# VectorE, not GpSimd, adds x to the copied sums; language rows, transposes and corrections change their places

## The diff under test

GpSimd's additions go to VectorE: four ahead of `gates(1)`, two before layer 1's gated rows are split, two after. The cast of the iota and the comparison with the language ids move from ahead of `gates(0)` to behind the split of m2b, and the ids are loaded ahead of x. TensorE's transposes of layer 0 move ahead of p4(0), all corrections ahead of p5(1), and the transposes of layer 1 and lora1 are set in another order. Two banks of `BANK_T` and `CORRECTIONS` change, and ScalarE's order follows.

```diff
@@ -44,9 +44,9 @@
 BANK_B = (5, 6, 0, 1, 7)
 BANK_SMALL = (2, 3, 4)
 BANK_C22, BANK_C12, BANK_C11, BANK_C21 = (5, 1), (6, 2), (7, 3), (0, 4)
-BANK_T = (3, 4, 4, 4)
-
-CORRECTIONS = [(3, 0, 3), (4, 3, 6), (3, 6, 8)]
+BANK_T = (3, 4, 4, 3)
+
+CORRECTIONS = [(2, 0, 3), (3, 3, 6), (4, 6, 8)]
 BANK_LAST = 5
 Q = HT // 2
 
@@ -165,10 +165,9 @@
                 sp.dma_start(s1[:, k, a:b], s1_d[k, :, a:b]).then_inc(in_s1[n], 16)
             sp.dma_start(m2b, m2b_d).then_inc(in_m2b, 16)
             sp.dma_start(m1[:], m1_d).then_inc(in_m1, 16)
+            sp.dma_start(ids[:], ids_d).then_inc(in_ids, 16)
             for h in range(HALVES):
                 sp.dma_start(xt[:, h], xt_d[h]).then_inc(in_x[h], 16)
-                if h == 0:
-                    sp.dma_start(ids[:], ids_d).then_inc(in_ids, 16)
             sp.dma_start(b2[:], b2_d).then_inc(in_b2, 16)
             sp.dma_start(bias[:], bias_d).then_inc(in_bias, 16)
             for n, (_, h, j, _, a, b) in enumerate(FINALS):
@@ -183,25 +182,6 @@
             pool.wait_ge(ident_set, 1)
             nc.gpsimd.affine_select(out=ident[:], in_=ident[:], compare_op=ALU.not_equal, fill=1.0, base=0,
                                     pattern=[[-1, P]], channel_multiplier=1).then_inc(ident_set, 1)
-
-            def add_term(u, term, h, j):
-                n = 4 * u + TERMS[term]
-                pool.wait_ge(term_out, n + 1)
-                nc.gpsimd.tensor_tensor(result[:, h, j, :], result[:, h, j, :], terms[:, n, :],
-                                        ALU.add).then_inc(x_plus, 1)
-
-
-            pool.wait_ge(x_hi, 4)
-            pool.wait_ge(x_lo, 4)
-            pool.wait_ge(s_sum, 4)
-            add_term(0, "P1", 0, 0)
-            add_term(0, "P5", 1, 2)
-            add_term(0, "P6", 0, 2)
-            add_term(0, "P7", 1, 0)
-            add_term(1, "P1", 0, 1)
-            add_term(1, "P5", 1, 3)
-            add_term(1, "P6", 0, 3)
-            add_term(1, "P7", 1, 1)
 
         @block.scalar
         def _(act):
@@ -291,13 +271,13 @@
             copy_term(0, "P6", BANK_C22[0])
             exponential(0)
             copy_term(0, "P7", BANK_C22[0])
+            hi_gated(0, 0)
+            hi_gated(0, 1)
             copy_term(1, "P1", BANK_C22[1])
             copy_term(1, "P5", BANK_C12[1])
-            hi_gated(0, 0)
-            hi_gated(0, 1)
+            exponential(1)
             copy_term(1, "P6", BANK_C22[1])
             copy_term(1, "P7", BANK_C22[1])
-            exponential(1)
             hi_gated(1, 0)
             hi_gated(1, 1)
 
@@ -394,6 +374,11 @@
                 dve.wait_ge(g_hi, n + 1)
                 lo(gt_l[layer][:, h, :], ps[:, BANK_T[n], :], gt_h[layer][:, h, :]).then_inc(g_lo, 1)
 
+            def add_term(u, term, h, j):
+                n = 4 * u + TERMS[term]
+                dve.wait_ge(term_out, n + 1)
+                add(result[:, h, j, :], result[:, h, j, :], terms[:, n, :]).then_inc(x_plus, 1)
+
             def finish(n):
                 u, h, j, bank, a, b = FINALS[n]
                 dve.wait_ge(x_plus, 4 * u + 4)
@@ -413,6 +398,11 @@
             for k in range(0, KC, 2):
                 dve.wait_ge(m2b_hi, k // 2 + 1)
                 lo(m2b_l[:, k:k + 2, :], m2b[:, k:k + 2, :], m2b_h[:, k:k + 2, :]).then_inc(m2b_lo, 1)
+            dve.wait_ge(iota_set, 1)
+            then(nc.vector.tensor_copy(iota[:], iota_i[:]))
+            dve.wait_ge(in_ids, 16)
+            then(nc.vector.tensor_tensor(lang[:], ids[:].unsqueeze(2).to_broadcast([P, NB, E]),
+                                         iota[:].unsqueeze(1).to_broadcast([P, NB, E]), ALU.is_equal))
             for d in range(NS):
                 lo_a(d)
             dve.wait_ge(in_m1, 16)
@@ -454,20 +444,23 @@
             lo_t(3)
             lo_s(4, 4)
             lo_t(4)
-            dve.wait_ge(iota_set, 1)
-            then(nc.vector.tensor_copy(iota[:], iota_i[:]))
-            dve.wait_ge(in_ids, 16)
-            then(nc.vector.tensor_tensor(lang[:], ids[:].unsqueeze(2).to_broadcast([P, NB, E]),
-                                         iota[:].unsqueeze(1).to_broadcast([P, NB, E]), ALU.is_equal))
             gates(0)
             lo_gated(0, 0)
             lo_gated(0, 1)
             dve.wait_ge(in_b2, 16)
             dve.wait_ge(b2_hi, 1)
             lo(b2_l[:], b2[:], b2_h[:]).then_inc(b2_lo, 1)
+            add_term(0, "P1", 0, 0)
+            add_term(0, "P5", 1, 2)
+            add_term(0, "P6", 0, 2)
+            add_term(0, "P7", 1, 0)
             gates(1)
+            add_term(1, "P1", 0, 1)
+            add_term(1, "P5", 1, 3)
             lo_gated(1, 0)
             lo_gated(1, 1)
+            add_term(1, "P6", 0, 3)
+            add_term(1, "P7", 1, 1)
             dve.wait_ge(in_bias, 16)
             for n in range(len(FINALS)):
                 finish(n)
@@ -630,37 +623,34 @@
             p3(0)
             p7(0)
             p2(0)
-            p4(0, BANK_C21[0])
-
-
-            p1(1)
             pe.wait_ge(small_out, NB)
-            p5(1)
             pe.wait_ge(ident_set, 2)
             transposes(0, 0)
             transposes(0, 1)
+            p4(0, BANK_C21[0])
+
+
+            p1(1)
+            pe.wait_ge(g_lo, 2)
+            for n in range(len(CORRECTIONS)):
+                corrections(n)
+            pe.wait_ge(corr_added, 1)
+            p5(1)
             p6(1)
-            pe.wait_ge(g_lo, 2)
-            corrections(0)
-            corrections(1)
-            pe.wait_ge(corr_added, 1)
-            corrections(2)
             p3(1)
             p7(1)
-            for n in range(4):
+            lora1(0)
+            lora1(1)
+            pe.wait_ge(corr_added, 3)
+            transposes(1, 0)
+            transposes(1, 1)
+            for n in (2, 3, 4, 6):
                 lora1(n)
-            pe.wait_ge(corr_added, 3)
+            pe.wait_ge(g_lo, 4)
             p2(1)
-            transposes(1, 0)
-            for n in (4, 5, 6):
-                lora1(n)
-            pe.wait_ge(g_lo, 3)
-            transposes(1, 1)
+            lora1(5)
             pe.wait_ge(b2_lo, 1)
-            lora2(0)
-            lora2(1)
-            pe.wait_ge(g_lo, 4)
-            for n in range(2, 7):
+            for n in range(7):
                 lora2(n)
             for n in (7, 8):
                 u, _, _, bank, a, b = FINALS[n]
```

## What the kernel has to compute

```python
# x (8, 128, 512); one language id per block of 128 tokens; 8 experts of rank 16
def layer(x, W, Wr, A, B, language=None, b=0):      # twice, top 2 of 8 experts
    base = x @ W.T + b
    logits = x @ Wr.T
    if language is not None:                        # the first layer alone
        logits = logits + one_hot(language) * 5.0
    weights, chosen = top_k(logits, 2); weights = softmax(weights)
    gates = sum(one_hot(chosen) * weights)
    h = einsum('btd,erd->bter', x, A)
    return base + 2.0 * einsum('bter,bte,eor->bto', h, gates, B)

out = x + layer(layer(x, W1, Wr1, A1, B1, ids), W2, Wr2, A2, B2, b=b2)
```

## Where the time went without the edit

| | |
|---|---|
| time, median of 3 | 75.33 us (75.15 to 75.74) |
| the profiled execution's own time, its span | 75.17 us, 73.4 us |
| busy TensorE | 69.1 us (94% of the span) |
| busy VectorE | 54.2 us (74%) |
| busy ScalarE | 31.9 us (44%) |
| busy GpSimd | 11.7 us (16%) |
| granted TensorE clock | 1.0 |
| GpSimd's eight additions, 128x512 | 10.9 us, mean 1371 ns |
| chain that ended last, share of TensorE | 85% |
| VectorE, language rows: start of the cast, start of the comparison, start of the logits behind it | 37.33, 38.66, 39.96 us |

### Its profile

The page is one execution under the profiler, slowest core; times in us unless marked ns, Lnnn a source line. Parts: engine busy times, 40 slices in busy tenths (PEclk is TensorE's granted clock), DMA queues, the critical chain, the costliest instruction groups (busy, mean ns, idle before and its releaser), DMA issues.

```text
span 73.4 us, 1131 instructions
## 1 busy us (share of the span) xinstructions
PE 69.1 (94%) x407; PEld 60.3 (82%) x407; DVE 54.2 (74%) x124; ACT 31.9 (44%) x57; POOL 11.7 (16%) x15
## 2 busy tenths in 40 slices
PE   5979999999999999999999999998999999999950
PEld 2259999999999999999888888868988888688940
DVE  0073599179999999999999998556794963499630
ACT  6166592689989990983733030563003021300000
POOL 4000000000000000000089460686003300000000
DMA  1999999950000000000000000000000000029962
GB/s 9 304 321 386 408 435 395 414 209 9 0 0 0 4 0 0 0 0 0 0 0 0 9 0 0 0 4 0 0 9 0 0 0 0 0 92 379 381 221 72
DMA packets 3173, 7.45 MB, mean 102 GB/s; under 512 B 608, under 2 KB 992, under 8 KB 2912
## 3 DMA queue, kind: packets, MB, share of 16 engines
q1 hardware_dynamic: 3168, 7.38, 26.7%
HBM read 5.28 MB, written 2.10 MB: 101 GB/s over the span
## 4 chain that ended last, share of the span: by engine, by line
PE 85%; DMA 4%; DVE 3%; ACT 3%; issue 1%; DVEq 0%; ACTq 0%
PE ps L479 25%; PE ps L481 24%; PE ps L480 24%; PE ps L594 4%; DMA s<-in_s 4%; PE ps L598 4%; PE ps L597 4%; DVE m2b_l L316 2%; PE ps L567 1%; DVE g_l L316 1%; ACT g_h L237 1%; ACT s L243 1%; ACT s_h L247 1%; ACT m2b_h L237 1%; DVE xt L401 1%
## 5 line engine op out<-in xcount | busy, mean ns | idle before, releaser
L190 POOL TENSOR_TENSOR xt<-xt,s 128x512 f32<-128x512 f32 x8 | 10.9, 1371 | 45.3 <-ACT s L243 45.3
L316 DVE TENSOR_TENSOR s_l<-s,s_h 128x1024 fp32r<-128x1024 f32 (+5 forms) x11 | 10.0, 935 | 2.5 <-ACT s_h L247 2.5
L243 ACT COPY s<-ps 128x512 f32<-128x512 f32 x8 | 4.7, 586 | 12.2 <-PE ps L481 12.2
L479 PE MATMUL ps<-cw_h,xt_h 128*128 128x272 f32 x32 | 9.3, 289 | 0.0
L480 PE MATMUL ps<-cw_l,xt_h 128*128 128x272 f32 x32 | 9.2, 288 | 0.0
L481 PE MATMUL ps<-cw_h,xt_l 128*128 128x272 f32 x32 | 9.2, 287 | 0.0
L401 DVE SCALAR_TENSOR_TENSOR xt<-ps,bias,xt 128x512 f32<-128x512 f32 (+1 forms) x9 | 5.7, 688 | 1.6 <-PE ps L481 1.6
L247 ACT CAST s_h<-s 128x256 fp32r<-128x256 f32 (+4 forms) x7 | 4.5, 668 | 3.7 <-DMA s<-in_s 3.6
L480 PEld LDWEIGHTS ps<-cw_l,xt_h 128*128 128x128 f32 x32 | 6.0, 189 | 0.0
L481 PEld LDWEIGHTS ps<-cw_h,xt_l 128*128 128x128 f32 x32 | 6.0, 188 | 0.0
L479 PEld LDWEIGHTS ps<-cw_h,xt_h 128*128 128x128 f32 x32 | 6.0, 188 | 0.0
(11 more groups left out here) (120 smaller groups left out, 173.1 us busy)
## 6 DMA issues: line engine op xcount, KB each, us to landing
xt<-in_xt SPq DMA_DIRECT2D x2, 1024.0 KB, 9.7
out<-xt SPq DMA_DIRECT2D x7, 256.0 KB, 2.1
s<-in_s SPq DMA_DIRECT2D x2, 516.0 KB, 5.7
m2b<-in_m2b SPq DMA_DIRECT2D x1, 512.0 KB, 6.8
s<-in_s SPq DMA_DIRECT2D x1, 324.0 KB, 4.3
m<-in_m SPq DMA_DIRECT2D x1, 272.0 KB, 7.1
s<-in_s SPq DMA_DIRECT2D x1, 260.0 KB, 2.9
s<-in_s SPq DMA_DIRECT2D x1, 256.0 KB, 3.1
```

What stands on the lines that cost most here:

```text
L190: nc.gpsimd.tensor_tensor(result[:, h, j, :], result[:, h, j, :], terms[:, n, :], ALU.add).then_inc(x_plus, 1)
L243: nc.scalar.copy(terms[:, n, :], ps[:, bank, :]).then_inc(term_out, 1)
L316: return nc.vector.tensor_tensor(out, whole, hi.bitcast(f32), ALU.subtract)
L479: nc.tensor.matmul(out, lhs[0], rhs[0], start=start, stop=False, skip_group_check=again)
```

## On the chip

The edit saved 1.5% of the run time.

| | before | after |
|---|---|---|
| time, median of 6 | 75.5 us (75.15 to 76.08) | 74.24 us (73.98 to 74.79) |
| ratio, 95% interval | | 0.9846 (0.9804 to 0.9888) |
| the profiled execution's own time, its span | 75.17, 73.4 us | 74.13, 72.3 us |
| start of TensorE's first block product, start of its last matmul | 34.45, 70.37 us | 34.43, 69.37 us |

The kernel is 1.5% faster (1.1 to 2.0%). Up to the first block product the two traces agree within 0.02 us, and behind the last matmul the tail is as long within 0.1 us. So the difference lies between the two starts of the last line of the table: 35.92 us before, 34.94 us after, 0.98 us less.

What follows compares the result with a forecast made beforehand. TensorE was taken to bound the kernel where the change acts; closing its two waits could save at most 0.51 + 0.24 = 0.75 us. Expected 0.5 to 0.75 us off, 74.7 us, range 74.3 to 75.3 us.

Steps and rivals of the forecast that it cites:

- only TensorE's waits can pay: On TensorE from 34 us on: only two waits for gates' low parts, 0.51 and 0.24 us, can be saved.
- the new places just fit: Layer 0's gated rows about 42 us, before transposes at 42.81; first correction's addition within 0.2 us of TensorE's arrival at p5(1).
- the way in which the forecast could have failed: VectorE additions of 1.2 us each: first correction's addition some 2 us late, TensorE waits, about 76.3 us; slower by over 1%: 0.09.
- What makes the gates early: VectorE's layer 0 chain: gated rows some 4 us earlier, without language rows (2.6 us) and short operations stretched while GpSimd ran.
- the ceiling of 0.75 us: Most the change could gain: TensorE's waits beyond the 0.23 us pace, 0.51 us for layer 0 plus 0.24 us for layer 1.

## Looking back

### Why the prediction was right, and what it undersized

**The main cause.** The kernel went from 75.5 to 74.24 us (ratio 0.9846) because TensorE, which runs almost without a pause, no longer waits for the low part of the transposed gates: ahead of the first correction for layer 0's, and in the middle of the lora2 products for layer 1's. From the start of its first block product to that of its last matmul it took 35.92 us before and 34.94 us after, 0.98 us less; 0.75 us of it are the two waits (0.51 and 0.24 us beyond the pace of one matmul every 0.23 us), and 0.21 us the slower first matmul behind each wait. The new order transposes layer 0's gated rows about 4 us earlier, and it fits because these rows start at 41.12 us instead of 45.58, now that GpSimd adds nothing beside VectorE.

**That only TensorE's waits can pay: right.** The prediction took nothing off for GpSimd's additions themselves, since TensorE did not wait for them. With the additions alone moved to VectorE, both old gaps of TensorE stayed (0.73 and 0.47 us from start to start). Two runs show the other side. With layer 0's transposes one block product later, the changed kernel took 75.58 us (ratio 1.0037), no faster than before; with layer 1's transposes two lora1 products later it took 74.75 us (ratio 0.994), so that over half of the gain was gone. In both traces the lost time shows mainly as new waits of TensorE.

**That the new places just fit: right, and shown to be tight.** The prediction said that the gated rows of layer 0 would be ready at about 42 us, before TensorE wants them from 42.8 us on; their second half was ready at 42.42 us. It said that four additions of 0.6 us ahead of the first correction's addition would let TensorE pass within 0.2 us of its arrival; TensorE did not wait, with under 0.2 us to spare. Moving only the additions to VectorE in the old order made the kernel 1.5% slower (ratio 1.0148), since TensorE then waited 1.27 us for that very addition. So the way in which the forecast could have failed was real. It did not happen, as the traces read, because each addition took 0.6 and not 1.2 us, and because TensorE now asks for the added correction 3.7 us after the low part of layer 0's gates is ready, where the old order asked after 2.1 us.

**What makes the gates early: right in sum, wrong in its parts.** The prediction gave 2.6 us to moving the language rows out of the chain and the rest to short operations no longer stretched by GpSimd. In fact nearly all of it is GpSimd: with the additions alone taken from it, and the language rows still in the chain, the gated rows started at 41.50 us instead of 45.58; with the whole change they start at 41.12. Put back into the chain of the changed kernel, the language rows took 0.45 us, and that kernel 74.03 us, no more than with them early. With the additions put back on GpSimd and everything else changed, the kernel was 2.4% slower than before the change (ratio 1.0244): an operation on eight elements took 1.15 us instead of 0.17, the two operations that make the gated rows 2.31 us instead of 1.30, and TensorE waited 1.31 and 0.95 us for the gated rows of the two layers. The Trainium skill, SBUF — State Buffer, section "Who interferes with whom", says that a VectorE instruction with two inputs in SBUF, or one in a mode that uses both ports, and a GpSimd instruction that reads SBUF block each other for the whole instruction, and that one with a single SBUF input outside those modes is not touched. The trace of that run agrees in both directions for two inputs: the first gated operation took 1.70 us beside an addition instead of 0.69, and GpSimd's first addition, begun during a VectorE subtraction of 128x512, took 1.87 us instead of 1.27. The index searches, which read the logits alone, took 0.15 us beside an addition and 0.16 us alone. The eight-element operation has a single input and was held up all the same; it fits only if it ran in a mode with both ports, which no row here shows.

**The size: the step that failed is the ceiling of 0.75 us.** It counted the wait from one matmul's start to the next and took the stream as running at pace again from there. The traces show that the first matmul behind each wait holds up the next one, by 0.10 and 0.11 us more than without a wait, so that the two waits were worth 0.96 us in all. So 74.7 us was 0.46 us too high, though in the range, and what came, faster by over 1%, had been given a chance of only 0.33. The rest of the difference is not resolved: the measured ratio allows a gain of 0.85 to 1.5 us, and the trace shows 0.98.

### What to carry to other kernels

When the limiting engine waits for a short chain on another engine, look for independent work to put between the request and the answer: here the answer came 2.6 us behind the first transpose, and one product of 1.4 us was too little where two were enough. Before moving work in time, see what runs beside the chain: an engine that the critical path does not wait for can still lengthen steps of it, as GpSimd did with VectorE's. Moving part of such a change alone may well be slower, as the additions without the new order were (ratio 1.0148) and the new order without the additions was (1.0244).

### What the runs showed of the hardware

- A TensorE wait costs more than its length: behind each of the two waits of the kernel before, the first matmul held the next one up by 0.10 us (0.16 instead of 0.06) and 0.11 us (0.34 instead of 0.23) more than without a wait. Its weight load started with it (both at 64.10 us) and not 0.22 us ahead. In the run with layer 1's transposes later, where TensorE was held up by 0.40 us, the same 0.11 us came back.
- A float32 addition of 128x512 took 0.68 us on VectorE (0.6 us from one to the next) and 1.27 to 1.87 us on GpSimd. Beside an addition on GpSimd that ended at 43.60 us, VectorE's eight-element `den` ended at 43.64 us, after 1.15 us instead of 0.17; beside one that ended at 45.84 us, a 128x512 operation with two inputs in SBUF ended at 46.39 us, after 1.70 us instead of 0.69. The index searches took 0.15 us beside an addition and 0.16 us alone.
